# A two-layer graph attention kernel: longer lags between scores, weighing and product, a seventh ring slot, another order on ScalarE, and a reordered layer's end

**Trace summary.** The page is one execution under the profiler, slowest core; times in us unless marked ns, Lnnn a source line. Parts: engine busy times, 40 slices in busy tenths (PEclk is TensorE's granted clock), DMA queues, the critical chain, the costliest instruction groups (busy, mean ns, idle before and its releaser), DMA issues.

```text
span 1668.1 us, 23318 instructions
## 1 busy us (share of the span) xinstructions
PE 1591.5 (95%) x8104; PEld 1321.9 (79%) x8104; DVE 1231.2 (74%) x1558; ACT 679.5 (41%) x1175; POOL 872.0 (52%) x807
## 2 busy tenths in 40 slices
PE   7899999999999999999889999999999999999996
PEld 6788888887888888887677878887888888888884
DVE  4677777777777777677636787787887888787885
ACT  4434444444444444444333444444434443444442
POOL 0155555555555555555512556555555556555565
PEclk9999999999999999999899999999999999999998
DMA  5267777777667777877915677776778777777774
GB/s 183 81 176 186 190 189 187 185 192 190 185 184 193 184 182 180 206 186 215 249 34 131 176 193 190 192 196 190 179 190 208 191 184 190 196 191 191 195 196 123
DMA packets 167748, 302.57 MB, mean 181 GB/s; under 512 B 39760, under 2 KB 68432, under 8 KB 167504
## 3 DMA queue, kind: packets, MB, share of 16 engines
q1 hardware_dynamic: 105808, 132.75, 32.5%
q0 software_dynamic: 36864, 134.23, 28.0%
q10 hardware_dynamic: 24960, 34.11, 8.5%
HBM read 157.29 MB, written 9.44 MB: 100 GB/s over the span
## 4 chain that ended last, share of the span: by engine, by line
PE 55%; DVE 22%; ACTq 6%; POOL 6%; ACT 5%; issue 3%; DMA 2%; SPq 0%; POOLq 0%
PE banks L474 18%; PE banks L363 10%; PE banks L365 9%; PE banks L364 9%; PE banks L476 8%; DVE neg_max L670 7%; DVE ring L698 7%; ACTq L269 6%; POOL a_lo L795 6%; DVE ring L703 4%; ACT a_hi L588 3%; DMA turned<-ring 1%; ACT ring L571 1%; DVE weight L689 1%; ACT factor L578 1%
## 5 line engine op out<-in xcount | busy, mean ns | idle before, releaser
L795 POOL TENSOR_TENSOR a_lo<-turned,a_hi 128x512 fp32r<-128x512 f32 x512 | 718.5, 1419 | 651.3 <-ACT a_hi L588 651.1
L474 PE MATMUL banks<-wh,a_hi 128*128 128x512 f32 x2048 | 757.7, 408 | 52.1 <-POOL a_lo L795 48.7
L571 ACT ACTIVATE ring<-banks,neg_max 128x1024 f32<-128x1024 f32 x256 | 285.9, 1117 | 818.2 <-DVE neg_max L670 818.2
L476 PE MATMUL banks<-wh,a_lo 128*128 128x256 f32 x2048 | 579.2, 283 | 0.0
L474 PEld LDWEIGHTS banks<-wh,a_hi 128*128 128x128 f32 x2048 | 389.8, 190 | 185.4 <-POOL a_lo L795 81.1
L670 DVE TENSOR_REDUCE neg_max<-banks 128x1 f32<-128x1024 f32 x256 | 311.0, 1215 | 256.7 <-PE banks L365 256.7
L363 PE MATMUL banks<-x_t,q_t 128*128 128x512 f32 x1024 | 405.8, 396 | 4.0 <-DVE x_t L634 2.4
L365 PE MATMUL banks<-x_t,q_t 128*128 128x512 f32 x1024 | 401.7, 392 | 0.0
L364 PE MATMUL banks<-x_t,q_t 128*128 128x512 f32 x1024 | 400.2, 391 | 0.0
L476 PEld LDWEIGHTS banks<-wh,a_lo 128*128 128x128 f32 x2048 | 391.9, 191 | 5.9
L698 DVE SCALAR_TENSOR_TENSOR ring<-ring,weight,load 128x1024 f32<-128x1024 f32 x256 | 376.9, 1472 | 11.5 <-DMA load<-adj 8.8
(11 more groups left out here) (60 smaller groups left out, 668.8 us busy)
## 6 DMA issues: line engine op xcount, KB each, us to landing
load<-adj POOLq DMA_DIRECT2D x256, 512.0 KB, 5.0
turned<-ring SPq DMA_DIRECT2D x1528, 64.0 KB, 4.0
turned<-ring ACTq DMA_DIRECT2D x520, 64.0 KB, 4.0
ring<-x SPq DMA_DIRECT2D x8, 512.0 KB, 5.2
rows<-x SPq DMA_DIRECT2D x32, 128.0 KB, 4.1
x_scratch<-rows SPq DMA_DIRECT2D x32, 128.0 KB, 4.0
rows<-x_scratch SPq DMA_DIRECT2D x32, 128.0 KB, 4.4
first_rows<-x SPq DMA_DIRECT2D x32, 128.0 KB, 3.9
```

Source lines behind the costliest of these rows:

```text
L474: nc.tensor.matmul(psum[:, bank, :], a_hi[:, s, b], wh[:, k].rearrange("p a d -> p (a d)"), start=start, stop=stop, skip_group_check=True)
L476: last = nc.tensor.matmul(psum[:, bank, 0:D], a_lo[:, s, b], wh[:, k, 0], start=False, stop=stop, skip_group_check=True)
L571: nc.scalar.activation(ring[:, i % RING, :].rearrange("p (r b j) -> p b r j", r=2, j=QUAD), psum[:, 2 * (i % 2):2 * (i % 2) + 2, :].rearra ...
L795: nc.gpsimd.tensor_tensor(a_lo[:, j % 2].rearrange("p b (r j) -> p b r j", r=QUADS), as_f32(turned[:, unit % 2, :, b:b + SUB, :]).rearrang ...
```

**Starting point.**

| what | value |
|---|---|
| time, three runs (us) | 1671.23, 1668.10, 1668.36; median 1668.36 |
| profiled execution: time, span (us) | 1670.49, 1668.1 |
| mean granted TensorE clock | 0.99 |
| busy share PE, DVE, ACT, POOL | 95%, 74%, 41%, 52% |
| PE busy in 200:400, 600:800, 1200:1400 (us of 200) | 197.09, 196.41, 196.63 |
| PE busy in 800:830 (us of 30), granted clock | 22.16, 0.83 |
| PE busy in 1640:1668 (us of 28), granted clock | 16.84, 0.91 |

**Reference program.**

```python
def _gat_layer(x, W, adj):          # x 4096 x 256, adj 4096 x 4096, W 256 x 512
    proj = x @ W
    Wh, Ws = jnp.split(proj, 2, axis=-1)
    scores = Wh @ Ws.T
    a = jax.nn.softmax(scores, axis=-1) * adj
    out = a @ Wh
    out = out + x
    return jax.nn.leaky_relu(out, 0.01)

y = x
for l in range(2):
    y = _gat_layer(y, W_stack[l], adj)
return _layernorm(x + y, axis=-1)   # over the 256 columns
```

**Change tried.** The weighing of a chunk comes five steps behind its scores and the product eight steps behind; the ring has seven slots. In a layer's last step of scores three chunks are weighed and two products made. ScalarE's order in a step is: first split, the four chunk factors, second split, block moves, exponential (it was splits, exponential, factors, moves). SyncE moves 7 or 5 of 8 blocks of a chunk by turns and ScalarE 1 or 3. VectorE weighs before it makes the row weights, and finishes rows before it takes the maximum. The loads of x at the layer's end, and some projections there, are put elsewhere in the order, and the first input's rows are loaded into one buffer instead of two.

```diff
-    RING = 6
+    RING = 7
-    LAG_WEIGH = 4
-    LAG_PRODUCT = 7
+    LAG_WEIGH = 5
+    LAG_PRODUCT = 8
-    LAG_LAST_ROWS = CPT - 1 + LAG_PRODUCT
+    LAG_LAST_ROWS = OFFSET - (TILES - 1) * CPT
...
-                drained = {CHUNKS: [4, 3], CHUNKS + 1: [2], CHUNKS + 2: [1]}
+                drained = {CHUNKS: [5, 4, 3], CHUNKS + 1: [2], CHUNKS + 2: [1]}
...
+        def products_at(step):
+            made = []
+            for of_layer in range(LAYERS):
+                n = step - of_layer * OFFSET
+                if LAG_PRODUCT <= n <= CHUNKS:
+                    made.append(of_layer * CHUNKS + n - LAG_PRODUCT)
+                if CHUNKS <= n <= OFFSET:
+                    made.append(of_layer * CHUNKS + n - LAG_PRODUCT + 1)
+            return made
...
-        X_LOADS = {CHUNKS - 6: [8], CHUNKS: [9, 10, 11, 12], CHUNKS + 1: [13], CHUNKS + 2: [14]}
-        X_TURNS = {CHUNKS: [8], CHUNKS + 1: [9, 10], CHUNKS + 2: [11], CHUNKS + 3: [12], CHUNKS + 4: [13],
-                   CHUNKS + 5: [14]}
+        X_LOADS = {CHUNKS - 6: [8], CHUNKS: [9, 10], CHUNKS + 1: [12], CHUNKS + 2: [13], CHUNKS + 3: [14]}
+        X_LOADS_BETWEEN = {CHUNKS: [11]}
+        X_TURNS = {CHUNKS: [8], CHUNKS + 1: [9, 10], CHUNKS + 3: [11], CHUNKS + 4: [12, 13], CHUNKS + 5: [14]}
...
         def sides_before(step):
-            return [("wh", WPAIRS + v) for v in range(EARLY)] if step == LATE_GROUP else []
+            return [("wh", WPAIRS + v) for v in range(EARLY - 2)] if step == LATE_GROUP else []
+
+        def sides_between(step):
+            return [("wh", WPAIRS + EARLY - 2 + v) for v in range(2)] if step == LATE_GROUP else []
...
         def sp_moves(i):
-            return chunk_moves[:5 if is_drained(i) else 6]
+            return chunk_moves[:5 if is_drained(i) or i % 2 else 7]
...
         @block.tensor
...
-                k = chunk_at(step - LAG_PRODUCT)
-                last_product = k is not None and k % CHUNKS == CHUNKS - 1
-                if last_product:
-                    product(2 * k)
-                    product(2 * k + 1)
+                if i is None or i % CHUNKS < LAG_PRODUCT:
+                    for k in products_at(step):
+                        product(2 * k)
+                        product(2 * k + 1)
                 if i is not None:
                     scores(i)
                 for side in sides_after(step):
                     make_side(side)
-                if k is not None and not last_product:
-                    product(2 * k)
-                    product(2 * k + 1)
+                if i is not None and i % CHUNKS >= LAG_PRODUCT:
+                    for k in products_at(step):
+                        product(2 * k)
+                        product(2 * k + 1)
...
         @block.scalar
...
-                k = chunk_at(step - LAG_PRODUCT)
-                if k is not None:
-                    split_a(2 * k)
-                    split_a(2 * k + 1)
+                subs = [2 * k + part for k in products_at(step) for part in range(2)]
+                summed = tile_at(step - CPT)
+                for j in subs[:1]:
+                    split_a(j)
+                if summed is not None:
+                    chunk_factors(summed)
+                for j in subs[1:2]:
+                    split_a(j)
+                for m in weighed_at(step):
+                    if not is_drained(m):
+                        move_blocks(m)
+                for j in subs[2:]:
+                    split_a(j)
...
                 i = chunk_at(step)
                 if i is not None:
                     exponentials(i)
-                for m in weighed_at(step):
-                    if not is_drained(m):
-                        move_blocks(m)
...
         @block.vector
...
+                for i in weighed_at(step):
+                    if not is_drained(i):
+                        weigh(i)
+                        turn_blocks(i)
                 if ready is not None:
                     row_weights(ready)
                 if late:
                     finish_rows(done)
                 for i in weighed_at(step):
-                    weigh(i)
-                    turn_blocks(i)
+                    if is_drained(i):
+                        weigh(i)
+                        turn_blocks(i)
+                if done is not None and not late:
+                    finish_rows(done)
+                if whole is not None:
+                    normalise_rows(whole)
+                if of_stats is not None:
+                    row_stats(of_stats)
...
                 if i is not None:
                     chunk_max(i)
...
-                if whole is not None:
-                    normalise_rows(whole)
-                if done is not None and not late:
-                    finish_rows(done)
-                if of_stats is not None:
-                    row_stats(of_stats)
```

More of the change, by code:

```diff
@@ L76, in gat_layernorm @@
         rows = sb("rows", [P, 2, D])
-        first_rows = sb("first_rows", [P, 2, D])
+        first_rows = sb("first_rows", [P, D])
         ident = sb("ident", [P, P])
@@ L86, in gat_layernorm @@
         row_inv = sb("row_inv", [P, 2])
[L87 to L91, removed]
+        of_rows = sb("of_rows", [P, 11])
+        stats, moments, var_eps = of_rows[:, 0:6], of_rows[:, 6:8], of_rows[:, 8:9]
+        minus_half, inv_std = of_rows[:, 9:10], of_rows[:, 10:11]
         psum = ctx.enter_context(nc.psum_tensor("banks", [P, 8, BANK], F32))
@@ L143, in gat_layernorm, with row_steps @@
         ROW_STEPS = [1, 5]
+        def row_steps(t):
+            return ROW_STEPS[0] * min(t, TILES) + ROW_STEPS[1] * max(t - TILES, 0)
         def as_f32(ap):
@@ L187, in weighed_at, with ring_at @@
             return made
+        def products_at(step):
[7 more added lines that the diff above has]
+            return made
         def is_drained(i):
             return i % CHUNKS >= CHUNKS - CPT
-        X_LOADS = {CHUNKS - 6: [8], CHUNKS: [9, 10, 11, 12], CHUNKS + 1: [13], CHUNKS + 2: [14]}
-        X_TURNS = {CHUNKS: [8], CHUNKS + 1: [9, 10], CHUNKS + 2: [11], CHUNKS + 3: [12], CHUNKS + 4: [13],
-                   CHUNKS + 5: [14]}
+        def ring_at(i):
+            return ring[:, i % RING, :]
+        X_LOADS = {CHUNKS - 6: [8], CHUNKS: [9, 10], CHUNKS + 1: [12], CHUNKS + 2: [13], CHUNKS + 3: [14]}
+        X_LOADS_BETWEEN = {CHUNKS: [11]}
+        X_TURNS = {CHUNKS: [8], CHUNKS + 1: [9, 10], CHUNKS + 3: [11], CHUNKS + 4: [12, 13], CHUNKS + 5: [14]}
         X_BANKS = {8: 0, 9: 2, 10: 4, 11: 0, 12: 2, 13: 4, 14: 0, 15: 2}
         X_FREE = {8: 0, 9: 0, 10: 0, 11: 9, 12: 10, 13: 11, 14: 12, 15: 13}
-        X_SLOTS = {g: i % RING for g, i in ((10, CHUNKS - 6), (11, CHUNKS - 5), (14, CHUNKS - 4), (15, CHUNKS - 1))}
-        X_CHUNK = {10: CHUNKS - 6, 11: CHUNKS - 5, 14: CHUNKS - 4}
+        X_CHUNK = {10: CHUNKS - 7, 11: CHUNKS - 6, 14: CHUNKS - 5, 15: CHUNKS - 3}
+        X_SLOTS = {g: i % RING for g, i in X_CHUNK.items()}
         def x_groups_at(step):
@@ L226, in comes_later @@
             return kind == "q" and n % PAIRS > 0
-        side_order = [("q", 0)] + [s for step in range(STEPS) for s in sides_before(step) + sides_after(step)]
+        side_order = [("q", 0)] + [s for step in range(STEPS) for s in sides_before(step) + sides_between(step) + sides_after(step)]
         side_place = {s: n for n, s in enumerate(side_order)}
@@ L244, in gat_layernorm @@
         x_rows += [as_f32(q_t[:, p]).rearrange("p a k n -> p (a k n)") for p in range(2)]
-        x_rows += [ring[:, (CHUNKS - 6) % RING, :], ring[:, (CHUNKS - 5) % RING, :]] + x_rows[GROUPS:GROUPS + 2]
-        x_rows += [ring[:, (CHUNKS - 4) % RING, :], ring[:, (CHUNKS - 1) % RING, :]]
+        x_rows += [ring_at(X_CHUNK[10]), ring_at(X_CHUNK[11])] + x_rows[GROUPS:GROUPS + 2]
+        x_rows += [ring_at(X_CHUNK[14]), ring_at(X_CHUNK[15])]
         x_place = [g % 4 for g in range(GROUPS)] + [4, 5, 6, 7, 4, 5, 8, 9]
@@ L269, in move @@
                 queue.dma_start(as_f32(turned[QUAD * to:QUAD * (to + 1), u, r]).rearrange("p b j -> p (b j)"),
-                                ring[QUAD * r:QUAD * (r + 1), i % RING, q * BANK:(q + 1) * BANK]
+                                ring_at(i)[QUAD * r:QUAD * (r + 1), q * BANK:(q + 1) * BANK]
                                 ).then_inc(moved[u][to], 16)
@@ L286, in load_rows, with load_first_rows @@
                 sp.dma_start(rows[:, p, :], in_tiles[layer][t % TILES]).then_inc(rows_loaded[p], 16)
-                if layer == LAYERS - 1:
-                    sp.dma_start(first_rows[:, p, :], in_tiles[0][t % TILES]).then_inc(first_loaded[p], 16)
+            def load_first_rows(t):
+                if t > TILES:
+                    sp.wait_ge(row_step, row_steps(t - 1) + 3)
+                sp.dma_start(first_rows[:], in_tiles[0][t % TILES]).then_inc(first_loaded, 16)
             def store_rows(t):
@@ L299, in refill_rows, with wait_moved, load_next_x @@
                     load_rows(t + 2)
+            def wait_moved(i):
```

(58 more changed lines are left out.)

10 lines of the change are left out of this document (5 added, 5 removed).

**Estimate beforehand.** The prediction took TensorE to bound the kernel, with only its waits, chiefly for GpSimd's a_lo, to win: 15 (steps) + 6 (layer's end) + 2 (kernel's end) = 23 us off 1668.4, so 1645 us, range 1628 to 1663.

**After the run.** Change in run time: -3.0%.

The kernel after takes 1618.20 us (median of 4 executions, 1615.16 to 1621.85) against 1668.23 us: a ratio of 0.9699 with a 95% interval of 0.9671 to 0.9727. The two profiled spans are 1668.1 and 1613.3 us.

What follows compares the result with a forecast made beforehand.

Steps and rivals of the forecast that it cites:

- the largest term: Repeated steps: half of the 31.0 us of TensorE's waits for a_lo spread over the steps is won, 15 us.
- The step that failed: Whole kernel: only TensorE's waits can be won, 48.7 us for a_lo; half of the steps' 31.0 us counted, 15 us.
- The moves ahead of the exponential: Repeated steps: ScalarE's moves precede its exponential, so the next splits can start about a microsecond earlier, exceeding the 0.9 us waits.
- The strongest way to the other side: Layer's end 5 us longer, late exponential costing 8 us over 256 steps, nothing won: 1681 us; slower by over 0.2%: 0.09.
- The layer's end, 6 us: Layer's end, 800:900: two loads of x come later and one more product stands there; 6 us of 8.5 and lost clock.
- The kernel's end, 2 us: Kernel's end: the same extra product behind the last scores fills a wait, winning 2 us.
- The lags: Steps: ring slots and turned halves are reused at the same distance as before; no term in the sum.

**Why the prediction was wrong.**

It forecast 1645 us and faster; measured were 1618.2. The direction held, the size did not, and the mechanism was only in part the one named. That the direction held is partly luck: the edit on which the largest term rested, ScalarE's moves put ahead of its exponential, makes the kernel before slower when it is made alone.

**The main cause.** Once in nearly every tile of four steps (50 of 64 tiles), the old order let VectorE's weighing and GpSimd's low-half split run at once, and each held the other up by about 1 us (2.27 us for a weighing of 1.27; 3.52 us for two splits of 2.54). That made the next maximum, exponential, splits and product late. The proof is the kernel before with GpSimd's split replaced by memsets that read nothing: 1616.2 us with memsets 0.17 us shorter than the split, 1632.2 us with memsets 0.20 us longer than it, against 1668 to 1672 us. No weighing took over 1.29 us in either. The change removes the same collision by order: with the weighing five steps back it needs no fresh row weights and can stand ahead of them, and it ends before the splits begin. With the row weights put ahead of the weighing again, and all else as changed, the kernel took 1835.2 us, its row weights and that weighing both long once per tile (1.30 and 2.38 us). The prediction named neither the collision nor the place of the row weights as a source of gain; it said that VectorE's and GpSimd's total work hardly changes. VectorE became 104 us busier and GpSimd 59 us less busy. The trace of before had it in plain sight: a mean of 1472 ns for the weighing where single ones took 1.27 us.

**The step that failed: only TensorE's listed waits can be won, and half of 31.0 us of them in the steps gives 15 us.** The repeated steps (chunks 8 to 112 and 140 to 240, counted by the starts of the exponentials) gave 47.4 us in 204 steps. The prediction took the listed waits for a_lo (48.7 us over the span) as all there was to win, and the whole kernel won more than that. Nor did the 31.0 us all lie in the steps, at most 0.9 us each: 5.1 us was one wait in the first 100 us and 6.1 us (longest 3.6) stood in 900:1000, behind the change of layers, so about 20 us were left for the steps. The sum of listed waits was too small a measure, and the prediction halved it besides. TensorE before and after at the same place, the last score matmul and the first of the product (start, duration, wait):

```profile
403.90 0.39 PE L365 MATMUL banks<-x_t,q_t 128*128 128x512 f32 x1
405.15 0.50 PE L474 MATMUL banks<-wh,a_hi 128*128 128x512 f32 x1 [0.86 <-POOL a_lo L795]
```

```profile
401.28 0.39 PE L398 MATMUL banks<-x_t,q_t 128*128 128x512 f32 x1
401.51 0.39 PE L507 MATMUL banks<-wh,a_hi 128*128 128x512 f32 x1
```

Matmuls that flow start 0.23 us apart while each is drawn 0.39 us long. So a hole of 1.25 - 0.23 = 1.02 us is listed as 0.86, the matmul behind it is drawn 0.50 us long, and by the same two numbers (0.39 - 0.23) a hole under 0.16 us would not be listed at all. From one start to the next, in 250:750, the way from the last score to the product took 344 ns in the mean before and 220 after (about 85 times), and inside the product 241 and 123 ns against 235 and 117 (about 600 times each): 10 + 4 + 4 = 18 us in 83 steps, 0.22 us a step, which is the change of the step, where the list of waits before had 8.3 us for 200:750. The busy time of weight loads and the count show it at once. Windows of before and after (length, then busy us and count of TensorE's matmuls, of its weight loads, of VectorE, ScalarE and GpSimd):

```profile
200.00:400.00 200.00, 197.09 (x989) 162.77 (x988) 147.36 (x173) 82.64 (x146) 112.68 (x102) 1.00 0.72 186
```

```profile
200.00:400.00 200.00, 200.00 (x1028) 169.24 (x1027) 162.36 (x177) 83.16 (x153) 105.82 (x104) 1.00 0.73 195
```

TensorE's busy time rose by 1.5%, but matmuls and weight loads by 4%. The Trainium skill says in "Perfetto Trace Analysis", Identifying the Most-Contended Engine, that matmul busy time is no good measure of the distance to the limit, because matmuls are pipelined, and to read the busy share of weight loads; by that, the trace agrees: 162.77 to 169.24 of 200 us.

**The moves ahead of the exponential.** The prediction made this the mechanism of the steps: ScalarE issues its block moves ahead of the exponential and not behind it, so its splits start about a microsecond earlier. It is real: with the moves put back behind the exponential in the kernel after, the time was 1646.6 us, 28 us more. But the kernel after has three issues in every second step there, and the kernel before two in each; with two behind the exponential and the collision gone by memsets, the kernel before was as fast as the kernel after (1616.2 us). In the kernel before, the moves put ahead alone cost 69 us (1740.2), as the earlier splits then met the row weights too (1.30 us and not 0.23). It works only once the weighing is out of the way. How the 50 us divide between the two can't be stated as a sum; the parts don't add.

**The strongest way to the other side.** It feared a layer's end 5 us longer, the exponential held by the moves, and a cost of finishing rows ahead of the maximum: 1681 us in all. The first came about in its place and was outweighed: chunk 120 to 128 took 5.8 us longer, and the twelve chunks behind it 9.7 us less. The second did not happen in the kernel after, where the transposition comes in time: ScalarE's exponential waited for the maximum in 845.6 of its 856.6 us of idle time. It did where the row weights were put first again (1835.2 us). The third did not show: with rows finished behind the maximum again the time was 1622.0 us, within the scatter of the kernel after.

**The layer's end, 6 us.** The number came out, and little of it as forecast: chunk 112 to 140 gained 5.8 us, of which some 22 repeated steps at 0.23 us would be 5 (an estimate). The landing of a DMA that held it fell from 10.76 to 5.18 us, but TensorE's waits for a_lo went only from 13.7 to 12.7 us there, and the matmuls behind them again run at half clock (0.43 us from one to the next and not 0.24; granted clock 0.83 in 815:825).

**The kernel's end, 2 us.** The other way: from chunk 240 on it is 2.9 us longer. The extra product stands there, while the waits for a_lo are still there (10.9 us, 10.2 before in the same chunks).

**The kernel's start, nothing.** It gained 4.5 us up to chunk 8. One product less stands there, and the first one no longer waits: the waits for a_lo in the first 200 us fell from 6.4 us, 5.1 of them in one wait, to 0.3.

**The lags.** The prediction took them as neutral in the steps. The kernel with the new lags, ring, sharing of moves and layer's end, and every order inside a step as before, took 1801.0 us, 130 us more than the kernel before. In it ScalarE's splits come a third of a microsecond earlier, into the row weights. ScalarE issues one move and not two in that step, by the new sharing and not by the lags; what the lags cost or give by themselves was not measured. What they give here is freedom of order: the weighing can stand ahead of the row weights.

**What to carry to other kernels.**

When an instruction's mean is clearly above its median, look at what runs beside its long ones before anything else; on VectorE and GpSimd, order two-input instructions so that the one on the critical chain is over before GpSimd begins to read, and let small ones with slack collide in its place. Judge a pipelined TensorE by the step's length against the sum of start-to-start distances of its matmuls, or by weight loads per microsecond, not by listed waits. An edit that sets an engine's work earlier can cost more than it wins while a collision stands next to it, so a change of several parts is not the sum of its parts. A longer lag was worth here the reordering that it permits.

**What the runs showed of the hardware.**

GpSimd's tensor_tensor (128x512 f32, two inputs in SBUF) and VectorE's scalar_tensor_tensor with two SBUF tensors exclude each other in time: 2.27 us for 1.27, 3.52 us for 2.54 (two splits, the second alone 2.27 us). So do, at least in part, a 128x4 tensor_tensor (0.17 to 0.57 us), a 128x4 tensor_scalar (0.23 to 0.83 and 1.30 us) and the finishing of rows on two SBUF operands (median 0.42 to 1.40 us). VectorE's row addition with one operand in PSUM (mean 0.39 us), its max reduction (1.23) and its 32x32 transposition (1.25) kept their durations. GpSimd's memsets left the weighing alone (1289 ns at most in 256); beside them the 128x4 tensor_scalar took 0.47 us at most.

The Trainium skill has the rule in "SBUF — State Buffer", Who interferes with whom: VectorE and GpSimd share a port pair, a VectorE instruction with two SBUF inputs contends with a GpSimd instruction that reads SBUF but not with one that only writes, and the later one blocks until the first is through. The traces agree, in the turns to within 0.2 us and in the memset runs.

An issue of a DMA by ScalarE took about 0.6 us (1.24 us for two), and the activation behind it in program order began only after it: at 427.85 us behind issues that ended at 427.80, where the product had released its buffer at 427.4. In the kernel before it was the same: issues ended at 420.73 and 432.08, the activations behind them began at 420.78 and 432.13.
